# Score mask written as four products of 64 rows and 256 columns, one pair ahead of the mix and one behind it

## The diff under test

The two products of 128 rows and 512 columns ahead of the scores are taken out. In their place stand four products, each of 64 rows (one half of `masked`) and 256 columns (the same half of each of the four identities). The two of a pair use different halves of the rows and write different banks; the second pair (`swap`) swaps the banks. They are made for the next step: one pair between `own_term` or `keys` and `mix` of the step before, the other behind that `mix`. The wait for `sub` moves with the first pair, and a new semaphore `masked` orders the second pair and the scores behind them.

```diff
@@ program @@
-            ... "v_ps", "val", "s_ps", "peak", ...
+            ... "v_ps", "val", "masked", "s_ps", "peak", ...
@@ tensor engine @@
+            def mask(st, k, t, swap):
+
+
+                g = t * NG + st.group(k)
+                if swap:
+                    pe.wait_ge(s["masked"], 2 * g + 1)
+                elif t or st.on(k - 1):
+                    pe.wait_ge(s["sub"], g)
+                for r in range(2):
+                    half = slice(r * P // 2, (r + 1) * P // 2)
+                    mm = nc.tensor.matmul(psS[r ^ swap].rearrange("p (a q) -> p a q", q=P)[:, :, half], masked[half, :],
+                                          ident4[half, :, half], start=not swap, stop=False)
+                mm.then_inc(s["masked"], 1)
+
             def scores(st, k, t):
 
 
                 m, g = st.slot(k), t * NG + st.group(k)
                 pe.wait_ge(s["yT"], g + 1)
-                if t or st.on(k - 1):
-                    pe.wait_ge(s["sub"], g)
-                for h in range(2):
-                    nc.tensor.matmul(psS[h], masked[:, :], ident4[:, :, :].rearrange("p a q -> p (a q)"), start=True, stop=False)
+                pe.wait_ge(s["masked"], 2 * g + 2)
                 for q in range(HALF):
                     for h in range(2):
                         r, c = slice(h * C, (h + 1) * C), slice(q * P, (q + 1) * P)
@@ -720,8 +731,12 @@
                     keys(st, 1, 0)
                 if st.on():
                     own_term(st, 0)
+                if st.on(1):
+                    mask(st, 1, 0, False)
                 if st.on(-1):
                     mix(st, -1, 0)
+                if st.on(1):
+                    mask(st, 1, 0, True)
                 if st.on(2):
                     transposes(st, 2, 0)
 
@@ -736,8 +751,12 @@
                     probsT(st, -1, 1)
                 if st.on(1):
                     keys(st, 1, 1)
+                if st.on(1):
+                    mask(st, 1, 1, False)
                 if st.on(-1):
                     mix(st, -1, 1)
+                if st.on(1):
+                    mask(st, 1, 1, True)
                 if st.on(-2):
                     pe.wait_ge(s["hid"], st.group(-2) + 1)
                     if st.on():
```

More of the change, by code:

```diff
@@ L247, in program @@
             "t_sum", "t_mean", "t_xc", "t_sq", "t_ssq", "t_lnv", "t_rstd", "t_xn",
-            "xT_ps", "xT", "y_ps", "yT", "v_ps", "val", "s_ps", "peak", "sub", "exp", "den", "rden", "normed",
+            "xT_ps", "xT", "y_ps", "yT", "v_ps", "val", "masked", "s_ps", "peak", "sub", "exp", "den", "rden", "normed",
             "pT_ps", "pT", "own_ps", "mix_ps", "kept", "z", "tanh", "t_var", "hid", "w2_ps", "xb", "rows_new", "tT_ps", "tT", "logits_ps", "logits",
```

## The computation

```python
def _masked_attn(x, Wq, Wk, Wv, eye_mask, scale):
    q = jnp.einsum('bijd,ed->bije', x, Wq)
    k = jnp.einsum('bipd,ed->bipe', x, Wk)
    v = jnp.einsum('bipd,ed->bipe', x, Wv)
    scores = jnp.einsum('bijd,bipd->bijp', q, k) * scale
    scores = jnp.where(eye_mask[None, None], -jnp.inf, scores)
    attn = jax.nn.softmax(scores, axis=-1)
    return jnp.einsum('bijp,bipd->bijd', attn, v)
...
g_head = _masked_attn(g, Wq_head, Wk_head, Wv_head, eye_mask, scale)
g_tail = _masked_attn(swapaxes(g, 1, 2), Wq_tail, Wk_tail, Wv_tail, eye_mask, scale)
combined = jnp.concatenate([g, g_head, swapaxes(g_tail, 1, 2)], axis=-1)
h = silu(combined @ W1.T + b1)
return h @ W2.T + b2
```

## Where the time went without the edit

| what | before |
|---|---|
| time, median of 3 | 1235.22 us (1231.57 to 1242.78) |
| time of the profiled execution | 1234.02 us |
| its span | 1232.1 us |
| TensorE busy in the span | 1006.8 us (82%) |
| VectorE busy in the span | 893.2 us (72%) |
| first stage, 30 to 240 us: TensorE, VectorE busy | 208.55 and 154.22 of 210.00 us |
| second stage, 260 to 500 us: TensorE, VectorE busy | 229.04 and 204.29 of 240.00 us |
| granted TensorE clock in these two stretches | 1.00 and 1.00 of full speed |
| the mask's products (L680) | 128 of 128x512, 379 ns median |

### Its profile

How to read it: one execution, slowest core, us unless ns; L and a number is a source line. 1 busy time by engine, 2 the same in 40 slices (tenths; PEclk the granted TensorE clock), 3 DMA queues, 4 the chain that set the end, 5 groups by cost and what they waited for, 6 DMA issues and landing times.

```text
span 1232.1 us, 23825 instructions
## 1 busy us (share of the span) xinstructions
PE 1006.8 (82%) x6711; PEld 713.4 (58%) x6711; DVE 893.2 (72%) x1431; ACT 845.7 (69%) x1590; POOL 724.9 (59%) x803
## 2 busy tenths in 40 slices
PE   4999999989999999858776878878887788886165
PEld 2667676667777776633653555555655555654045
DVE  2777777558888888744752788887788888788650
ACT  3777777657777777635654888888688888787300
POOL 4555555427878878830112778887678778685011
PEclk9999999999999999956657899998699998799565
DMA  4333333124443434326001122222122232211710
GB/s 101 82 76 78 76 78 77 44 54 99 98 92 87 102 87 92 70 55 101 5 5 43 39 60 65 51 51 60 43 51 57 54 68 51 47 38 35 125 26 5
DMA packets 297299, 77.79 MB, mean 63 GB/s; under 512 B 292379, under 2 KB 296873, under 8 KB 297257
## 3 DMA queue, kind: packets, MB, share of 16 engines
q1 hardware_dynamic: 296024, 76.63, 29.2%
q0 software_dynamic: 512, 0.53, 0.2%
q10 hardware_dynamic: 720, 0.12, 0.1%
HBM read 51.80 MB, written 25.43 MB: 63 GB/s over the span
## 4 chain that ended last, share of the span: by engine, by line
PE 51%; issue 12%; DVE 11%; ACT 11%; POOL 9%; SPq 2%; DMA 1%; ACTq 1%; POOLq 0%; DVEq 0%
PE bank L709 5%; PE bank L684 5%; PE bank L661 5%; PE bank L694 5%; PE bank L846 3%; PE bank L779 3%; PE bank L615 3%; ACT zone L993 3%; DVE bank L1506 3%; PE bank L750 3%; PE bank L651 2%; PE bank L822 2%; PE bank L680 2%; PE bank L815 2%; PE bank L670 2%
## 5 line engine op out<-in xcount | busy, mean ns | idle before, releaser
L490 POOL TENSOR_TENSOR zone<-zone 128x1024 f32<-128x1024 f32 x64 | 121.4, 1896 | 149.8 <-DVE zone L1342 149.8
L855 PE MATMUL bank<-zone,ident 128*128 128x256 f32 x384 | 113.6, 406 | 21.1 <-DVE zone L1506 16.4
L846 PE MATMUL bank<-Wgblk,zone 128*128 128x128 f32 x768 | 130.2, 321 | 0.0
L474 POOL TENSOR_TENSOR zone<-zone 128x512 f32<-128x512 f32 x96 | 100.0, 1042 | 43.6 <-ACT zone L923 34.2
L846 PEld LDWEIGHTS bank<-Wgblk,zone 128*128 128x128 f32 x768 | 109.9, 221 | 26.1 <-issue 26.1
L1506 DVE TENSOR_TENSOR bank<-zone,bank 128x256 f32<-128x256 f32 (+1 forms) x224 | 112.4, 502 | 9.0
L482 POOL TENSOR_TENSOR zone<-zone 128x512 f32<-128x512 f32 x96 | 99.8, 1040 | 22.1 <-ACT zone L941 16.7
L1310 DVE TENSOR_REDUCE zone<-bank 128x8 f32<-128x1024 f32 x64 | 78.1, 1220 | 34.8 <-PE bank L684 34.8
L855 PEld LDWEIGHTS bank<-zone,ident 128*128 128x128 f32 x384 | 71.7, 199 | 53.2 <-DVE zone L1506 36.6
L1340 DVE TENSOR_REDUCE zone<-zone 128x8 f32<-128x1024 f32 x64 | 77.8, 1216 | 28.2 <-ACT zone L986 28.2
L1506 DVE TENSOR_TENSOR zone<-zone,bank 128x512 f32<-128x512 f32 (+1 forms) x128 | 76.9, 616 | 21.4 <-PE bank L855 19.1
(11 more groups left out here) (225 smaller groups left out, 2634.2 us busy)
## 6 DMA issues: line engine op xcount, KB each, us to landing
zone<-in_x SPq DMA_DIRECT2D x128, 128.0 KB, 2.4
zone<-x_d SPq DMA_DIRECT2D x128, 128.0 KB, 2.4
xn_d<-zone SPq DMA_DIRECT2D x64, 128.0 KB, 2.0
zone<-xn_d SPq DMA_DIRECT2D x64, 128.0 KB, 2.4
x_d<-zone SPq DMA_DIRECT2D x64, 128.0 KB, 2.1
out<-zone SPq DMA_DIRECT2D x64, 128.0 KB, 2.0
zone<-in_L_ffn_weight SPq DMA_DIRECT2D x4, 1024.0 KB, 9.5
zone<-in_L_ffn_weight SPq DMA_DIRECT2D x8, 512.0 KB, 10.5
```

The lines of the kernel that those rows point to most:

```text
L474: nc.gpsimd.tensor_tensor(flat(r.dst[m]), flat(r.src[m]), across(r.stats[m][:, 1, :]), ALU.subtract)\
L490: nc.gpsimd.tensor_tensor(prob[m], prob[m], den[m][:, 1, :].unsqueeze(2).broadcast_to([P, K, P]), ALU.mult)\
L846: mm = nc.tensor.matmul(sigma[:, t, i * P:(i + 1) * P], xT[m][:, i * P:(i + 1) * P], Wgblk[:, t, :], start=False, stop=i == G - 1)
L855: mm = nc.tensor.matmul(mixed[:, o * K * CH:(o + 1) * K * CH], w[:, :], products[:, i, :], start=sign == 0, stop=sign == 1)
```

## Timing with the edit

Change in run time: +0.41%.

The kernel became slower by a little: the ratio to the kernel before is 1.0041, with a 95% interval from 1.0021 to 1.0061. The median of 20 executions is 1236.94 us (1232.12 to 1246.69), that of the kernel before in 20 executions is 1231.16 us (1228.23 to 1242.78).

What follows compares the result with a forecast made beforehand. The prediction took TensorE to bound both stages. Savings of 4 us in the first and 2 us in the second sum to 6 us less, giving 1229 us, with a range from 1219 to 1239 us.

Steps and rivals of the forecast that it cites:

- 2 in the second: Second stage: nearly all of the gain is lost to a new loop, leaving 0.05 us a step, under 2 us over 32.
- The step of the prediction that failed: Second stage: the first pair falls into the 0.33 us gap ahead of the mix, which would save 0.33 us a step.
- the loop: Second stage: mix, VectorE's work to the subtraction, first pair, mix; 8.1 and 8.7 us, mean 8.4, against 8.48 now.
- the 1.4 us for the pair, the mix and their latencies: Second stage: part of the closed loop's length, added to VectorE's 6.71 us, or about 7.3 us in every other step.
- The side-by-side pairs: TensorE, both stages: a pair's two products run together in the two row halves, an estimated 0.2 us for a pair.
- the first stage's gain of 4 us: First stage, TensorE busy: 0.53 us for the mask less 0.4 for both pairs, 0.13 us a step over 32 steps.

Runs made afterwards that it cites:

- the first four experiments: Changed kernel, second stage altered: second pair ahead of scores, 0.9965; both pairs there, 1.0045; whole mask behind mix, 1.0034; ScalarE's tanh behind input copy, 0.9960 (ratios to kernel before).
- the last two experiments: Changed kernel, second stage altered: first pair behind mix, second ahead of scores, 0.9973; whole mask directly ahead of scores, 0.9947 (ratios to kernel before).

## Afterwards

### Why the prediction was wrong

Forecast was a gain of 6 us, 4 in the first stage and 2 in the second. Measured was a loss: a ratio of 1.0041, about 5 us more. By stages, in the two profiles, the first gained 0.8 us and the second lost 7.1 us. The forecast 1229 us was counted from a median of three, 1235.22 us, 4 us above the median of twenty; that 1236.94 us lies no further from it is no support for the working, as the change went the other way.

**The main cause: half of the mask was moved from a place where TensorE had time to one where it had none.** In the second stage each step runs through a closed chain, which can be cut in three parts. "First pair" and "second pair" are the two halves of the new mask in the order in which they are made. Times are us between the starts on TensorE, in the shorter kind of step; "other step" is the longer kind, in most rows held by the wait for the subtraction:

| mask in the second stage | mix to token logits | to token transposes | to next mix | step | other step | second stage |
|---|---|---|---|---|---|---|
| before: whole, ahead of the scores | 2.11 | 2.75 | 3.62 | 8.48 | 8.48 | 274.18 |
| changed: a pair on each side of the mix | 2.33 | 2.75 | 3.61 | 8.69 | 8.85 | 281.23 |
| one pair ahead of the mix, one ahead of the scores | 2.11 | 2.75 | 3.61 | 8.47 | 8.84 | 276.90 |
| one pair behind the mix, one ahead of the scores | 2.33 | 2.75 | 3.61 | 8.69 | 8.70 | 279.51 |
| both pairs ahead of the scores | 2.11 | 2.96 | 3.61 | 8.68 | 8.91 | 282.12 |
| whole, behind the mix | 2.45 | 2.76 | 3.61 | 8.82 | 8.83 | 281.34 |
| whole, ahead of the scores, with the new completion wait | 2.11 | 2.82 | 3.62 | 8.55 | 8.55 | 276.22 |
| changed, ScalarE's tanh moved behind its input copy | 2.32 | 2.26 | 3.64 | 8.22 | 8.85 | 273.90 |

The first part is the mix, the pair behind it and the second-layer products of the MLP (W2), and TensorE sets it. The second part is set by ScalarE before and after the change: logits copy, tanh and input copy follow the token logits one after another and take 2.75 us up to the token transposes. The mask of 0.53 us lay beneath them and cost nothing. With the tanh moved out of that chain the part took 2.26 us, TensorE's own work there. Only with both pairs ahead of the scores, or with the whole mask there and a completion wait, is TensorE's work the longer, by 0.21 and 0.07 us. The third part ends with ScalarE's copy of the probabilities. Only the first part is paid in full, and there the pair behind the mix added 0.22 us. With one pair behind the mix and the other moved ahead of the scores, so that none stood ahead of the mix, the second stage was 5.3 us longer than before; that is the larger part of the 7.1 us. With the second pair taken from behind the mix to the place ahead of the scores, and the first pair left ahead of the mix, the stage gave 4.3 us back and the ratio came to 0.9965 (0.9936 to 0.9994).

**The step of the prediction that failed** was that moving the first pair into the gap ahead of the mix would save 0.33 us a step in the second stage before the loop takes it back. It took TensorE's 0.53 us for the mask as paid, with 0.2 us for a pair put in its place, because TensorE showed no idle time around it. The removed 0.53 us saved nothing: the token transposes were due 2.75 us behind the token logits with or without it, and a gap of 0.42 us opened in front of them.

**The loop was right in kind and 0.1 us short.** It was forecast that the mix, VectorE's work up to the subtraction, the first pair and the next mix would close a loop of 8.1 and 8.7 us. With the tanh moved behind the copy both steps waited for the subtraction and took 8.22 and 8.85 us, mean 8.53 and not 8.4. The mis-sized term is the 1.4 us for the pair, the mix and their latencies: from the end of the subtraction, through pair and mix, to VectorE's use of the mix it was 1.52 us (403.74 to 405.26 in the changed kernel). In the changed kernel the loop holds only every other step, at 8.85 us; without it, with a pair kept behind the mix and the other moved ahead of the scores, the second stage was 1.7 us shorter. The two costs don't add: a step takes the longer of its chains.

**The side-by-side pairs were right, the first stage's gain of 4 us was not.** The forecast there was 0.53 us for the mask less 0.4 for two pairs, 0.13 us a step. A pair of products has a merged record of 0.28 us, and the record of one product is 279 ns, so they run together. Each pair costs 0.21 us between starts, as forecast (0.2). The missed term is the neighbour: of the 0.53 us 0.1 are lost in front of the 64-row scores, for the same two products cost 0.44 us behind the mix, and now the transposes lose them and take 0.59 in place of 0.49 us. So the mask's 0.53 us became 0.42 + 0.10, and the stage gained 0.8 us. The Trainium skill says in "TensorE: Matmul & The Clock Gate", Part 3, The mechanism, that products in different row groups start some 4 ns apart, so that a pack lasts hardly longer than one product. By that rule a pair would last some 283 ns, an estimate from the 4 ns and the trace's 279 ns, and the trace's 0.28 us agrees.

**What stays open.** The two stages of the changed kernel say 6.2 us more, the ratio about 5 (2.6 to 7.5), so they agree. In four kernels the total was better than the stages, against the kernel before:

| mask in the second stage | two stages, us | by the ratio, us (95%) | at a clock of 0.895, us |
|---|---|---|---|
| one pair ahead of the mix, one ahead of the scores | +1.9 | -4.3 (-7.9 to -0.7) | +1.8 |
| one pair behind the mix, one ahead of the scores | +4.5 | -3.3 (-8.0 to +1.5) | +2.6 |
| whole, ahead of the scores, with the new completion wait | +1.2 | -6.5 (-11.3 to -1.6) | -2.8 |
| changed, tanh moved | -1.1 | -4.9 (-8.2 to -1.6) | -3.4 |

Much of this goes with the granted clock. Within each kernel the span of an execution falls with its mean granted clock: 31 executions of the kernel before, made beside the first four experiments, lie near a line that falls by 9.1 us for 0.01 more clock, at a correlation of -0.94. The last column compares the kernels at the same clock of 0.895 on such lines (1228.3 us for that kernel before, 1229.5 us beside the last two experiments). The first row then agrees with its stages; the other three stay 1.9 to 4.0 us below theirs. The clock may itself follow from how a kernel runs, so this shows what goes together and not a cause. Part of it lies in the mixed stretch between the stages: 28.5 and 28.7 us in the two profiles with a granted clock of 1.00 there, 29.7 to 30.5 us in the four with 0.94, 31.4 us in the two with 0.87. The untouched code behind the attention took 672.8 to 688.1 us in the eight profiles, with a granted clock of 0.84 or 0.85 from 560 to 1215 us. What moves the clock, and whether the place of the mask has a part in it, wasn't isolated. So the cause is shown in the stage, and only to within some microseconds in the total.

### What to carry to other kernels

An engine without idle time isn't always the one that is paid for: follow who would wait if the work were gone. Here TensorE was full for 2.75 us only because ScalarE's three operations took just as long, so work there was free, and the same kind of work 2 us earlier cost its full length. Before moving work on an in-order engine, cut the step at the points where it waits for others, and count added work only in the parts that the engine itself sets.

A new wait ahead of old work closes a new loop; work out its length for each kind of step, as the longer chain wins in each step for itself. And when products are split into halves of the array, count the neighbours and the completion waits as well as the products.

### What the runs showed of the hardware

- A completion wait on TensorE's own product costs time. With both pairs of 64-row products ahead of the scores and no work between, the second pair starts 0.35 us after the first, which it waits for, and not 0.21 us, as mix or transposes behind a pair do without such a wait. The scores behind the second pair, which wait for it, also start after 0.35 us. The Trainium skill says in "Perfetto Trace Analysis", Per-engine timelines, that TensorE's semaphore update follows the acknowledgement from PSUM, after the estimated end in the profile; the 0.35 us against the record's length of 0.28 us agree.

The weight loads (PEld) of the second pair and of the scores in that kernel; the first pair starts at 409.40:

```profile
409.75 0.10 PEld L682 LDWEIGHTS bank<-ident,masked 64*128 64x128 bf16 x2 [0.25 <-PE bank L682]
410.10 0.97 PEld L695 LDWEIGHTS bank<-zone 64*128 64x128 f32 x16 [0.25 <-PE bank L682]
```

- Transposes directly in front of the 64-row scores keep TensorE for 0.59 us, in front of the whole mask for 0.49 us. In front of the scores the whole mask took 0.53 us, behind the mix and in front of the 128-row W2 products 0.44. The weight loads show what goes with this 0.1 us. In the kernel before, the mask's load, behind transposes of the same tile shape, starts 0.10 to 0.11 us ahead of its first product in all steps from 280 to 500 us and in 20 of 31 of the first stage (230.46 and 230.56 in one of them). The load of the scores, where the shape changes from 128 to 64 rows, never does: it starts with their first product (231.09), and so it does after the change, where the transposes stand in front of them (229.51). No run varied the shape alone, so the reason isn't shown.

```profile
230.46 0.21 PEld L680 LDWEIGHTS bank<-ident,masked 128*128 128x128 bf16 x2
231.09 0.97 PEld L684 LDWEIGHTS bank<-zone 64*128 64x128 f32 x16 [0.42 <-issue]
```

- The span of one kernel's executions goes with their mean granted clock: among the executions of the kernel before, made beside the first four experiments, it was 1218.1 us at 0.904 and 1236.6 us at 0.888.
